# Stacked scores with K and Q made one group earlier, and two normalisations moved to GpSimd

### What does this kernel compute?

```python
deq = (clip(round(weight / scale + zero_point), -128, 127) - zero_point) * scale   # scale from min and max of the table
h = gamma * normalise(deq[ids] + base_pe) + beta
# attention: 16 heads of 16, causal within the 128 tokens
q, k, v = (layernorm(h) @ W.T + b for W, b in (Wq, Wk, Wv))
attn = softmax(where(mask, q @ k.T / 4, -10000)) + 1e-9
h = h + (attn @ v) @ Wo.T + bo
# feed-forward: 8 experts of 128, best 6 by router weight, and a shared one of 256
z = layernorm(h)
y = sum_over_best_6(softmax(z @ router) * ((silu(z @ w_gate) * (z @ w_up)) @ w_down))
h = h + y + (silu(z @ ws_gate) * (z @ ws_up)) @ ws_down
```

### What was edited?

The scores: the three pass terms (high Q with high K, high with low, low with high) are stacked along the contraction rows. `q_st` and `k_st` hold three times 32 rows, for two heads at a time, so four heads take the mask matmul and two matmuls of 256 columns. The layout is made through device memory: K and Q are each written out whole (512 KB per group each) and read back by nine transfers per group, 1.5 MB in all. The pipeline gets one more stage, p, so K, Q and V of a group are made a step later than its embedding and a step before its scores; the projections go to the PSUM banks `b_pt` and `b_ct` in slots 0 and 1 instead of `b_s` in slot 9. The first two normalisations move from VectorE to GpSimd, with the mean negated beforehand (`turn`) so that they add and multiply. Of the eight copies of transposed probabilities of a group, the last two go from VectorE to ScalarE. Small tiles with 8, 16 or 24 rows or columns (`rsm`, `rT`, `lT`, `wparts`, `wT`, `pick_r`, `sel_b`) are padded to 128.

```diff
+PAIRS = HEADS // 2
+TERMS = ((0, 0), (0, 1), (1, 0))
...
-        kbd = sb("kbd", [P, 2, GS, KT, HT, SEQ], F32R)
+        q_st = sb("q_st", [P, PAIRS, GT], F32R)
+        k_st = sb("k_st", [P, PAIRS, 2, GT], F32R)
+        q_rows = nc.dram_tensor("q_rows", (2, KT, P, GT), F32, kind="Internal").ap()
+        k_rows = nc.dram_tensor("k_rows", (2, KT, P, GT), F32, kind="Internal").ap()
...
-            for a in range(3, groups - 2):
-                step(a + 1, a, a - 1, a - 2)
+            for p in range(3, groups - 2):
+                step(p + 1, p, p - 1, p - 2, p - 3, p % 2)
...                                                    # SyncE
+                if p is not None:
+                    if later(p):
+                        sp.wait_ge(st_ready, at(p - 1, STACK, STACK))
+                    sp.wait_ge(k_ready, at(p, KT, KT))
+                    sp.dma_start(k_rows.rearrange("c t p n -> p (c t) n"),
+                                 kT.rearrange("p c t n -> p (c t) n")).then_inc(k_out, 16)
+                    sp.wait_ge(q_ready, at(p, KT, KT))
+                    sp.dma_start(q_rows.rearrange("c t p n -> p (c t) n"),
+                                 qT[:].bitcast(F32).rearrange("p c t n -> p (c t) n")).then_inc(q_out, 16)
                 if c is not None:
                     sp.wait_ge(out_ready, at(c, 1, 1))
                     sp.dma_start(out[...], ob).then_inc(out_sent, 16)
-                    for j in range(HT):
-                        sp.dma_start(kbd[DK * j:DK * j + DK, :, :, :, j, :]..., kT[...]).then_inc(kbd_ready, 16)
+                if p is not None:
+                    if later(p):
+                        sp.wait_ge(s_done, at(p - 1, STEPS, STEPS))
+                    sp.wait_ge(k_out, at(p, 16, 16))
+                    for i, (_, part) in enumerate(TERMS):
+                        for b in range(2):
+                            r = 2 * DK * i + DK * b
+                            sp.dma_start(k_st[r:r + DK, :, b, :].bitcast(F32),
+                                         k_rows[part].rearrange("t (u b r) n -> b r (t u) n", b=2, r=DK)[b]).then_inc(st_ready, 16)
+                    sp.wait_ge(q_out, at(p, 16, 16))
+                    for i, (part, _) in enumerate(TERMS):
+                        r = 2 * DK * i
+                        sp.dma_start(q_st[r:r + 2 * DK].bitcast(F32),
+                                     q_rows[part].rearrange("t (u r) n -> r (t u) n", r=2 * DK)).then_inc(st_ready, 16)
...                                                    # GpSimd
+            def normalise(g, x, mn, rs, y, turned, rstd, done):
+                pool.wait_ge(turned, at(g, 1, 1))
+                pool.wait_ge(rstd, at(g, 1, 1))
+                held(pool, 0)
+                for s in range(GS):
+                    pool.tensor_scalar(y[:, s, :], x[:, s, :], mn[:, s:s + 1], rs[:, s:s + 1],
+                                       ALU.add, ALU.mult).then_inc(done, 1)
...
+                    if e is not None and t == 8:
+                        low_part_of(f, 1)
+                        if later(e):
+                            pool.wait_ge(z_posed, at(e - 1, 1, 1))
+                        normalise(e, h, mn2, rs2, z, turned2, rstd2, z_ready)
                     for g, n in ffn_steps(t, f, c):
-                        if 1 <= n <= UNITS:
+                        if 1 <= n <= UNITS and not (t == 8 and e is not None):
                             low_part(g, n - 1)
                         if SHARED <= n < UNITS:
                             weigh(g, n)
+                    if e is not None and t == 0:
+                        normalise(e, xe, mn1, rs1, xn, turned1, rstd1, normed1)
...                                                    # ScalarE
+                    if a is not None and t in (8, 9):
+                        keep_pT(act.copy, act, a, t - 2)
...                                                    # VectorE
-                    if e is not None and t == 7:
-                        norm2(e)
-                    if a is not None and 2 <= t < 2 + STEPS:
-                        keep_pT(a, t - 2)
+                    if a is not None and 2 <= t < 8:
+                        keep_pT(dve.tensor_copy, dve, a, t - 2)
-                    if e is not None and t == 0:
-                        norm1(e)
...                                                    # TensorE, scores of four heads
                 pe.matmul(b_s[q % 2][:], ident_b[:], mask_b[:].unsqueeze(1).broadcast_to([P, 4, P]), start=True, stop=False)
-                t, heads = c // 2, slice(c % 2 * 4, c % 2 * 4 + 4)
-                m = passes(b_s[q % 2][:], [x[:, t, SEQ * s:SEQ * s + SEQ] for x in qT],
-                           [kbd[:, part, s, t, heads, :].rearrange("p j n -> p (j n)") for part in range(2)], start=False)
+                for i in range(2):
+                    m = pe.matmul(b_s[q % 2][:, GT * i:GT * i + GT], q_st[:, 2 * c + i, SEQ * s:SEQ * s + SEQ],
+                                  k_st[:, 2 * c + i, :, SEQ * s:SEQ * s + SEQ], start=False, stop=(i == 1))
...
+                    if p is not None and t == 0:
+                        pe.wait_ge(zT_ready, at(p, 1, 1))
+                        project(1, b_pt).then_inc(k_done, 1)
+                    if p is not None and t == 1:
+                        if f is not None:
+                            pe.wait_ge(vs_ready, at(f, 1, 1))
+                        project(0, b_ct).then_inc(q_done, 1)
```

More of the change, by code:

```diff
@@ L68, in later, with beyond @@
     return not (isinstance(g, int) and g == 0)
+def beyond(g, n):
+    return not (isinstance(g, int) and g < n)
 def build(nc, ids, table, base_pe, gamma, beta, wq, bq, wk, bk, wv, bv, wo, bo,
@@ L147, in build @@
         gi = sb("gi", [P, GS], I32)
-        xe, xn, h, z, hb = (late_view(GS, D) for _ in range(5))
+        xe, xn, h, z, hb_even = (late_view(GS, D) for _ in range(5))
+        hb = [hb_even, sb("hb_odd", [P, GS, D])[:]]
         raw = xe
@@ L162, in build @@
         nm = sb("nm", [P, STEPS, 4])
-        sm, rsm = sb("sm", [P, GS, HEADS]), sb("rsm", [P, GS, HEADS])
+        sm, rsm = sb("sm", [P, GS, HEADS]), sb("rsm", [P, GS, P])
         pr = early_view(PRS, 4, SEQ)
         pT = [early_view(4, SEQ), early_view(4, SEQ), late_view(4, SEQ)]
-        rT = pair("rT", [HEADS, GT])
+        rT = pair("rT", [P, GT])
         cu = early_view(GS, KT * SEQ)
@@ L228, in build @@
         ROUTE = 12
-        KBD = 16 * HT
+        STACK = 16 * 3 * len(TERMS)
         W_LOADS = 16 * 28
         def bodies(step, eng):
[L235 to L238, removed]
-            for a in range(3, groups - 2):
-                step(a + 1, a, a - 1, a - 2)
[L241 to L244, removed]
+            step(0, None, None, None, None, 1)
+            step(1, 0, None, None, None, 0)
+            step(2, 1, 0, None, None, 1)
+            step(3, 2, 1, 0, None, 0)
+            for p in range(3, groups - 2):
+                step(p + 1, p, p - 1, p - 2, p - 3, p % 2)
+            step(groups - 1, groups - 2, groups - 3, groups - 4, groups - 5, groups % 2)
+            step(None, groups - 1, groups - 2, groups - 3, groups - 4, (groups - 1) % 2)
+            step(None, None, groups - 1, groups - 2, groups - 3, groups % 2)
+            step(None, None, None, groups - 1, groups - 2, (groups - 1) % 2)
+            step(None, None, None, None, groups - 1, groups % 2)
         def has_next(e):
@@ L257, in ffn_steps, with keep_pT @@
                     yield f, n
+        def keep_pT(copy, eng, a, q):
+            eng.wait_ge(p_posed, at(a, STEPS, q + 1))
+            if q >= PTS:
+                eng.wait_ge(pv_done, at(a, OCTS, (q - PTS) // 2 + 1))
+            elif later(a):
+                eng.wait_ge(pv_done, at(a - 1, OCTS, OCTS))
+            copy(pT[q % PTS].rearrange("p j n -> p (j n)"), b_pt[:]).then_inc(pT_ready, 1)
         block = ctx.enter_context(nc.Block())
@@ L276, in _, with step @@
                 load_chunk(c, c % RING)
-            def step(e, a, f, c):
+            def step(e, p, a, f, c, odd):
+                if p is not None:
[7 more added lines that the diff above has]
+                                 qT[:].bitcast(F32).rearrange("p c t n -> p (c t) n")).then_inc(q_out, 16)
                 if c is not None:
@@ L374, in step @@
                             weigh(g, n)
-                    if t == 1 and has_next(e):
+                    if e is not None and t == 0:
+                        normalise(e, xe, mn1, rs1, xn, turned1, rstd1, normed1)
+                    if t == 2 and has_next(e):
                         gather(e + 1)
@@ L378, in step @@
                         rstd(f, mean3, GS, mv3, ve3, rs3, var3, rstd3, 1, slice(0, GS))
-                    if a is not None and t == 3:
-                        residual(a)
+                    if p is not None and t == 3:
+                        residual(p, odd)
                     if e is not None:
@@ L456, in high_part, with squash, step @@
```

(128 more changed lines are left out.)

223 lines of the change are left out of this document (102 added, 121 removed).

### What does the profiler show before the change?

How to read it: one execution, slowest core, us unless ns; L and a number is a source line. 1 busy time by engine, 2 the same in 40 slices (tenths; PEclk the granted TensorE clock), 3 DMA queues, 4 the chain that set the end, 5 groups by cost and what they waited for, 6 DMA issues and landing times.

```text
span 3304.2 us, 72843 instructions
## 1 busy us (share of the span) xinstructions
PE 2998.6 (91%) x25346; PEld 2630.9 (80%) x25346; DVE 2553.4 (77%) x5949; ACT 1790.9 (54%) x6982; POOL 1458.5 (44%) x1938
## 2 busy tenths in 40 slices
PE   0008999999999999999999999999999999999998
PEld 0006888888888888888888888888888888888887
DVE  8986777777777777777777777777777777777774
ACT  1004565566555655565556555655565555555653
POOL 3002444445444544454445444444444444444543
PEclk9999999999999999999999999999999999999998
DMA  8741011101110111011111111111101110111010
GB/s 301 238 162 27 21 24 24 27 21 24 24 27 21 24 26 25 21 23 27 24 23 22 27 24 24 20 27 24 25 19 27 24 26 18 27 24 26 19 20 11
DMA packets 115567, 129.16 MB, mean 39 GB/s; under 512 B 13404, under 2 KB 103660, under 8 KB 115204
## 3 DMA queue, kind: packets, MB, share of 16 engines
q1 hardware_dynamic: 99488, 101.84, 13.7%
q0 software_dynamic: 6144, 16.79, 1.8%
q10 hardware_dynamic: 9572, 5.91, 0.7%
HBM read 74.15 MB, written 16.78 MB: 28 GB/s over the span
## 4 chain that ended last, share of the span: by engine, by line
PE 89%; ACT 1%; DVE 1%; issue 1%; POOL 0%; SPq 0%; DMA 0%; POOLq 0%; DVEq 0%
PE b_g L845 11%; PE b_g L847 9%; PE b_g L846 9%; PE b_pt L878 7%; PE b_s L846 5%; PE b_s L845 5%; PE b_s L847 5%; PE b_y L845 5%; PE b_y L846 5%; PE b_y L847 4%; PE b_ct L894 4%; PE b_s L864 4%; PE b_m L1014 3%; PE b_m L845 2%; PE b_ct L995 1%; PE b_m L846 1%
## 5 line engine op out<-in xcount | busy, mean ns | idle before, releaser
L443 ACT ACTIVATE early<-b_s,nm 128x128 f32<-128x128 f32 x2048 | 725.5, 367 | 344.1 <-DVE nm L635 335.7
L365 POOL TENSOR_TENSOR hh_lo<-late,hh_hi 128x256 fp32r<-128x256 f32 x640 | 475.2, 742 | 692.4 <-ACT hh_hi L456 688.8
L845 PE MATMUL b_g<-z2T_hi,gu_w_hi 128*128 128x256 f32 x2560 | 770.7, 301 | 0.0
L847 PE MATMUL b_g<-z2T_hi,gu_w_lo 128*128 128x256 f32 x2560 | 715.1, 279 | 0.0
L846 PE MATMUL b_g<-z2T_lo,gu_w_hi 128*128 128x256 f32 x2560 | 713.1, 279 | 0.0
L361 POOL TENSOR_TENSOR late<-late 128x256 f32<-128x256 f32 x512 | 398.8, 779 | 627.0 <-issue 358.5
L679 DVE SCALAR_TENSOR_TENSOR late<-late,b_g 128x256 f32<-128x256 f32 x640 | 266.0, 416 | 418.1 <-ACT late L531 410.8
L845 PEld LDWEIGHTS b_g<-z2T_hi,gu_w_hi 128*128 128x128 f32 x2560 | 483.2, 189 | 75.7 <-issue 54.7
L846 PEld LDWEIGHTS b_g<-z2T_lo,gu_w_hi 128*128 128x128 f32 x2560 | 483.8, 189 | 0.0
L847 PEld LDWEIGHTS b_g<-z2T_hi,gu_w_lo 128*128 128x128 f32 x2560 | 481.8, 188 | 0.0
L443 ACT ACTIVATION_READ_ACCUMULATOR early<-b_s,nm 128x1 f32 x2048 | 416.4, 203 | 0.0
(11 more groups left out here) (152 smaller groups left out, 7178.9 us busy)
## 6 DMA issues: line engine op xcount, KB each, us to landing
early<-in_table SPq DMA_DIRECT2D x58, 866.5 KB, 4.4
kbd<-early SPq DMA_DIRECT2D x512, 64.0 KB, 2.5
out<-late SPq DMA_DIRECT2D x64, 256.0 KB, 2.1
late<-in_table,gi POOLq DMA_INDIRECT x128, 2.9
late<-in_down ACTq DMA_DIRECT2D x1, 1024.0 KB
late<-in_gate ACTq DMA_DIRECT2D x2, 512.0 KB
late<-in_up ACTq DMA_DIRECT2D x2, 512.0 KB
late<-in_wq ACTq DMA_DIRECT2D x1, 256.0 KB
```

The source lines that it names most:

```text
L365: pool.tensor_tensor(hh[1][:, u % HBUF, :], hw[:, u % 2, :], hh[0][:, u % HBUF, :].bitcast(F32), ALU.subtract).then_inc(h_lo, 1)
L443: act.activation(pr[:, q % PRS, j, :], b_s[q % 2][:, SEQ * j:SEQ * j + SEQ], ACT.Exp, bias=nm[:, q, j:j + 1], accum_out=sm[:, s, hd:hd + 1 ...
L845: pe.matmul(dst, lhs[0], rhs[0], start=start, stop=False, **kw)
L847: return pe.matmul(dst, lhs[1], rhs[0], start=False, stop=stop, **kw)
```

### What were the times without the change?

| | |
|---|---|
| median of three runs | 3303.26 us (3301.93 to 3304.97) |
| profiled execution | 3306.04 us, span 3304.2 us, granted clock 0.995 of full speed |
| TensorE busy | 2998.6 us, 91% of the span |
| VectorE busy | 2553.4 us, 77% |
| ScalarE busy | 1790.9 us, 54% |
| GpSimd busy | 1458.5 us, 44% |
| TensorE's share of the chain that ended last | 89% |
| all waits of TensorE's matmuls between 1500 and 1980 us | 4.7 us, on ScalarE's copy of `wT`, 10 times |
| matmul L995 of one group and of the next | starts at 1504.13 us and 1551.17 us |
| `kbd` transfers (512) | 64 KB each, 2.5 us from issue to landing |

### Faster or slower?

Run time went up by 1.3%.

The changed kernel takes 3346.1 us (median of four runs, 3344.09 to 3347.92) against 3302.65 us before: ratio 1.013, 95% interval 1.0113 to 1.0148. It is 1.3% slower, where 3135 us had been forecast.

What follows compares the result with a forecast made beforehand. TensorE was taken as the bound: 3.5 us saved over 64 groups (224 us), less 15 us for the added stage, gives about 3095 us; 40 us of new waits make 3135 us, range 3075 to 3240.

Steps and rivals of the forecast that it cites:

- TensorE bounds the kernel, so columns taken from it come out of the time.: Where the change acts: TensorE, busy 46.53 of 47 us a group, waits for almost nothing, so removed columns save time.
- The size of the column saving: Scores on TensorE: 0.46 us saved eight times a group, 3.7 us; padded router transposes give back 0.2, leaving 3.5 us.
- I allow 0.6 us of new waits per group.: Waits from the fixed orders of VectorE, GpSimd and ScalarE work and from shared banks: 0.6 us a group, 40 us.
- The projections of Q and K: K, Q and transposed z pass through banks shared with the probabilities; counted within the 0.6 us of waits per group.
- The strongest way to slower is GpSimd.: Slot 8: a 4 us normalisation stalls TensorE some 4.5 us a group, ending near 3370 us; chance of slower overall 0.08.
- The extra pipeline stage: One more pipeline stage adds a nearly empty step at each end of the kernel, an estimated 15 us.
- the fed time of 43.5 us a group: Group time with TensorE always fed, about 3095 us for the kernel; the prediction expected slightly worse feeding.

### Why was the prediction wrong?

The kernel became 1.3% slower (3346.1 us, ratio 1.013) where 5% faster had been forecast. The main cause: of the 3.7 us of TensorE time that the stacked scores save per group only some 0.8 us were worth anything, since VectorE held the same pace as TensorE, in some slots through a loop with ScalarE and in others by its own full list; and the change then lengthened these stretches. With the scores shortened by as many columns and nothing else moved, the old kernel went only from 3304.41 to 3255.32 us, 49 us of the 236 on paper. The changed kernel lies another 91 us above that. Putting three pieces of its work in other positions of their lists, with no work added or removed, takes it from 3346.1 to 3243.05 us: statistics on VectorE, the router's transposes on TensorE, and the low part of Q on VectorE, which by the traces brought nothing.

- **"TensorE bounds the kernel, so columns taken from it come out of the time."** This is the step that failed. It read the 46.53 of 47 busy us, and TensorE's 89% of the chain that ended last, as the only limit; neither number tells that no other chain is as long. VectorE takes the maximum of each quarter of the scores. In slots 0 to 3 of a step these maxima were 3.64 us apart with all columns, and 3.63 to 3.71 us apart in the old kernel with 0.46 us less of TensorE per quarter. The period belongs to a loop: ScalarE's exponentials wait for the maximum, its tanh for the feed-forward stands behind the exponentials, VectorE's gate waits for the tanh, and the next maximum stands behind the gate. With three maxima taken ahead of the gate, the shortened old kernel's maxima moved to 3.14 to 3.42 us apart and its time from 3255.32 to 3229.41 us. The same opening with all columns kept gave 3313.36 us against 3303.58: TensorE and the loop were two limits of nearly equal length, and relieving either alone brings little or nothing. From slot 3 to slot 6 the limit is VectorE's own work: with the shortened scores it was busy 8.59 of 8.86 us there. Its average over the group, 36 of 47 us, hid that. This second part is read from the traces; no run took work off VectorE there.
- **The size of the column saving, 0.46 us a quarter and 3.5 us a group after the padding.** Right: a quarter of the scores fell from 0.91 to 0.45 us, and TensorE's busy time by 3.5 us a group.
- **"I allow 0.6 us of new waits per group."** The term that was mis-sized: in the changed kernel TensorE idles 4.6 us a group, all of it behind VectorE. The allowance assumed that an engine busy some 33 of 43.5 us has room; what counts is where the awaited instruction stands in its list, and how full the list is just there. The largest single case: VectorE's statistics of the second normalisation were put behind the gate of the first feed-forward unit, and the score maxima of slots 6 and 7 moved from 5.30 to 6.27 us apart. With them ahead of the gate again the kernel took 3287.02 us, 59 us less.
- **The projections of Q and K.** The prediction counted only their banks. They left slot 9 of the step, where before 24 matmuls covered the router's chain on VectorE (ready at 1588.95 us, needed at 1590.17), and in their absence TensorE waits 1.30 us for the router's weights. In slots 1 and 2 they lengthen the intervals of the score maxima from 3.63 to 4.34 and 4.42 us. In return the stretch from slot 7 to the next slot 0 is shorter (19.83 us; 21.12 in the old kernel with the shortened scores). This is read from the traces; the projections alone were not moved back in a run, nor were the two copies that went from VectorE to ScalarE.
- **"The strongest way to slower is GpSimd."** The rival held that a normalising operation could take GpSimd 4 us and stall TensorE. The kernel did become slower, but not in this way: one takes GpSimd 0.56 us, and with both normalisations back on VectorE the kernel took 3356.45 us, no better.
- **The extra pipeline stage.** Of the 43 us lost, 40 are the 0.62 us per group times 64, which leaves some 3 us for the additional steps at the ends, not the 15 estimated. No run tested this alone.

What stays open: the fed time of 43.5 us a group was not reached; the best run that keeps all the work of the changed kernel needs 46.02. After the three moves TensorE's largest wait is for the third normalisation, 1.4 us a group, and no run took that chain alone.

### What carries over to other kernels?

A busy engine is not proof of a single limit. Before pricing work taken off it, look for two other engines that wait for each other in turn, follow one turn through their lists, and compare its period with the time between the same instructions on the busy engine. If they agree, the saving arrives only when the loop is opened too. Look also for stretches in which another engine is busy throughout, since its average over the whole period hides them. When work is moved between slots, check in the trace what it covered where it was, and what now stands behind it in each engine's list.

### What did the runs show of the hardware?

The third normalisation costs VectorE far more than the other two: two operations of 128x256 take 2.02 us here, but 0.74 us in slot 0 of the kernel before (1557.25, L608), where GpSimd runs nothing beside them. Here GpSimd's residual runs beside the slow pair. VectorE's and GpSimd's timelines of the changed kernel:

```profile
1596.09 2.02 DVE L690 TENSOR_SCALAR late<-late,mv,rs 128x256 f32<-128x256 f32 x2 [0.46 <-POOL rs L378]
```

```profile
1595.96 1.27 POOL L411 TENSOR_TENSOR hb_odd<-late,bo_s 128x512 f32<-128x512 f32 x1
```

Both operations of the pair are slow, 1.30 and 0.81 us, where one alone takes 0.41. The residual begins 0.13 us before the first and ends at 1597.23, 0.16 us before the first does. GpSimd's next operation (L423, 1597.20 to 1597.97) runs beside the second, which ends at 1598.11, 0.14 us later. The Trainium skill, in "SBUF — State Buffer", section "Who interferes with whom", says that a VectorE operation in a 2-port mode and a GpSimd operation contend for one port pair, that the first to issue holds it for its whole instruction, and that the other fully blocks. The trace agrees in the order and in the delay, 2.02 against 0.74 us. It does not show a full stop, since each operation ends sooner after GpSimd's than the 0.41 us that it takes alone, and no row shows in which mode it ran. No run here moved the residual away, so its price in the kernel's time is not known.
